# Layer 0: the output parts are turned whole and added by one VectorE instruction, instead of multiplied by a folded identity

## The chip, the core and the metric

The kernel runs on one core of one Trainium2 chip. A core has TensorE (matrix products, results into PSUM), VectorE (DVE), ScalarE (ACT), GpSimd (POOL), SyncE (SP, which here issues DMAs) and 16 DMA engines. Each engine works through its own list of instructions in order; semaphores connect them. The metric is the device time of one execution in microseconds (us); lower is better. The kernel before took 770.31 us (median of 3 runs, 770.26 to 773.26).

## The reference

`x` is 2048 x 256 in fp32, `adj` a sparse 2048 x 2048 matrix of 0 and 1 with a full diagonal. Two layers run one after the other, each with a residual and a normalisation of the rows:

```python
# layer 0: attention with 8 heads of 32 columns, keys x2, values v
scores = einsum('hnd,hmd->hnm', q * 32 ** -0.5, k)
attn   = softmax(where(adj > 0, scores, -9e15), axis=-1)
x      = layernorm(x + einsum('hnm,hmd->hnd', attn, vv))
# layer 1: similarity of rows, masked, softmax
Wh  = x @ W.T
sim = Wh @ Wh.T / (norms * norms.T + 1e-8)
out = layernorm(x + softmax(where(mask, sim, -inf), axis=1) @ Wh)
```

## The kernel before

**Steps.** Layer 0 is 64 steps: 8 heads times 8 blocks of 256 rows. Heads 0 and 1 are interleaved by halves (`BLOCKS`), then heads 2 to 7 follow, 8 steps each. In step k, TensorE computes the scores of steps k+1 and k+2, turns (transposes) the probabilities of step k and multiplies the turned probabilities of step k-1 with the values; the other engines do what belongs between. The order of the work in a step is written out by hand, one string for each engine:

- TensorE, `PE_ORDER`: `V0 V1 V2 V3 S12 T0 T1 T2 S13 T3 T4 F T5 P S20 T6 T7 S21`. `V` are quarters of the value product (L694), `S` score units of two 128x512 matmuls (L623; `S12` is unit 2 of step k+1), `T` groups of four 128x128 transposes into one of three banks `turn_ps` (L643), `F` is `finish` (L647 to L656), `P` is eight transposes that prepare half of a later head (L603 to L606).
- ScalarE, `ACT_ORDER`: `C0 C1 O0 C2 C3 C4 C5 E0 C6 C7 E1`. `C` copies a turned group to `pt` (L890), `O` copies the output bank to `o_part` (`take_o`, L896), `E` is the exponential of a 128x2048 tile, with its sum (L882).
- VectorE, `DVE_ORDER`: `M0 M1 C1 M2 M3 F0 P0 C5 C6 C7`. `M` masks a score unit, finds the running extreme and moves it to `prob` (L1077), `C` are the copies that `DVE_UNITS` gives to VectorE (L1104; two or three of C1, C5, C6 and C7 in a step), `F` is `finish` (L1107 to L1119), `P` the cast of a prepared half (L1097).

**Slots.** Score units, prepared halves and finished outputs share two PSUM slots `score_ps[:, 0 or 1, :]` of 1024 fp32 each, in turn. `UNITS` lists them in the order of use; unit n may be filled once unit n-2 is emptied (`take_unit`, semaphore `unit_emptied`, raised by VectorE). In an even step the list is S12, S13, F, then P where there is one, S20, S21. So F's slot is used again by S21 in a step without P, and by S20 in a step with P. `F` runs in even steps from k=2 to k=62, and once more behind the loop (k=64, at the seam to layer 1): 32 calls. `P` runs in steps 0, 1, 11, 12 and then in 18, 20, 26, 28, 34, 36, 42, 44, 50 and 52.

**The finished output.** A value product has 32 columns for each head, so it would fill a quarter of the array's columns. L694 gives each of four groups of key tiles its own 32 partitions of `o_ps`: the output of a row block is there four times, as partial sums over a quarter of the key tiles each, stacked in groups g of 32 partitions (partition g*32+d holds column d). After two steps `o_ps` holds 512 rows; ScalarE copies it to `o_part` (128 x 512, four parts of 128 rows), and `finish` on TensorE turns each part and adds up its four groups in one product with `fold`, a 128x32 matrix of four 32x32 identities stacked. The slot then holds 4 x 32 finished columns, and `finish` on VectorE takes the reciprocals of the row sums (L1111) and multiplies them in on the way to `attn` (L1116), which empties the slot. `fold` is made at the start on POOL, from `ident`, by three additions (L524, L527), ahead of small constants for which TensorE's warming transposes (L700) wait.

Of the kernel before, what the change touches and what calls it, by code (L numbers as in the profile page):

```python
# [41 lines left out]
ALU = mybir.AluOpType  # L42
ACT = mybir.ActivationFunctionType

P = 128
# [8 lines left out]
def build(nc, x, adj, x2, v, W, out):  # L54
    N, D = x.shape
    HD = D // HEADS
# [3 lines left out]
    QT = 2  # L60
# [24 lines left out]
    def head_of(s):  # L85
        return BLOCKS[s][0]

    def tile_of(s):

        return BLOCKS[s][1] * QT  # L90
# [22 lines left out]
    def unit(*key):  # L113

        n = UNITS.index(key)
        return n % 2, n
# [34 lines left out]
    with ExitStack() as ctx:  # L151
        def sb(name, shape, dt=F32):
            return ctx.enter_context(nc.sbuf_tensor(name, shape, dt))

        def sem(name):
            return ctx.enter_context(nc.semaphore(name))


        score_ps = ctx.enter_context(nc.psum_tensor("score_ps", [P, 2, CH], F32))
# [4 lines left out]
        mask = sb("mask", [P, NT, N], BF16)  # L164
        ident = sb("ident", [P, P])
        sum_cols = sb("sum_cols", [P, 2, 2])
        fold = sb("fold", [P, HD])
        wt = sb("wt", [P, KT, D])
        attn = sb("attn", [P, NT, D])
        prob = sb("prob", [P, 4, N])  # L170
# [10 lines left out]
        with ExitStack() as layer0:  # L181
            def sb0(name, shape, dt=F32):
                return layer0.enter_context(nc.sbuf_tensor(name, shape, dt))
# [7 lines left out]
            o_part = sb0("o_part", [P, 2 * QB])  # L191
# [21 lines left out]
        first_k, first_q, far_q = sem("first_k"), sem("first_q"), sem("far_q")  # L213
        const_made = sem("const_made")
        const_step = sem("const_step")
        fold_step = sem("fold_step")
        replicated = sem("replicated")
        hi_made = sem("hi_made")
        parts_made = sem("parts_made")
# [58 lines left out]
        def head_cols(h):  # L278
            return slice(h * HD, (h + 1) * HD)
# [76 lines left out]
        def released(n):  # L356

            return n - E_LEAD if keys_of(n) // CT == block_of(n) else last_use(n)[1] - 1 - SIM_LEAD
# [5 lines left out]
        for n in SIMS:  # L364
            i = min(holders, key=lambda i: (-NT, i) if holders[i] is None else (released(holders[i]), i))
# [115 lines left out]
        def _(pool):  # L481
# [39 lines left out]
                                                ALU.subtract).then_inc(parts_made, 1)  # L521

            pool.wait_ge(const_made, 1)
            nc.gpsimd.tensor_tensor(fold[:], ident[:, 0:HD], ident[:, HD:2 * HD], ALU.add).then_inc(fold_step, 1)  # L524
            for g in (2, 3):
                pool.wait_ge(fold_step, g - 1)
                nc.gpsimd.tensor_tensor(fold[:], fold[:], ident[:, g * HD:(g + 1) * HD], ALU.add).then_inc(fold_step, 1)  # L527
            nc.gpsimd.memset(sum_cols[:], 0.0).then_inc(const_step, 1)
            pool.wait_ge(const_step, 2)
            nc.gpsimd.memset(sum_cols[:, 0, 0:1], 1.0).then_inc(const_made, 1)  # L530
# [31 lines left out]
            for c in range(CHUNKS):  # L562
                for ot in range(KT):
                    pool.wait_ge(lo_taken, KT * c + ot + 1)
                    cols = slice(c * CC, (c + 1) * CC)
# [19 lines left out]
        def _(pe):  # L585
            def take_unit(n):

                if isinstance(n, int) and n < 2:
                    return
                pe.wait_ge(unit_emptied, n - 1)  # L590
# [56 lines left out]
            def finish(slot, n, pairs):  # L647

                take_unit(n)
                if pairs == 2:  # L650
                    pe.wait_ge(fold_step, 3)
                pe.wait_ge(o_taken, pairs)
                for i in range(2 * QT):
                    mm = pe.matmul(score_ps[:, slot, i * HD:(i + 1) * HD], o_part[:, i * P:(i + 1) * P], fold[:],
                                   start=True, stop=True)
                mm.then_inc(unit_filled, 1)  # L656

            def step(k):
                def T(u):
                    turn(k, u)  # L660

                def V(g):
                    if g == 0 and k % 2 == 1:
                        pe.wait_ge(o_taken, (k - 1) // 2 + 1)
                    pv_body(k - 1, g)

                def S(dk, c):
                    if k + dk < STEPS:
                        scores(k + dk, c, *unit("qk", k + dk, c))

                def F():
                    if k % 2 == 0:
                        finish(*unit("fin", k), k // 2 + 1)

                def prepare():
                    if k in PREPS:
                        h, i = PREPS[k]
                        prep(i, *unit("prep", k), (h - 1) * 4 + i * 2 + 2)

                for op in PE_ORDER.split():  # L680
                    kind, args = op[0], [int(a) for a in op[1:]]
                    {"T": T, "V": V, "S": S, "F": F, "P": prepare}[kind](*args)
# [30 lines left out]
            for it in range(KT):  # L713
                for ot in range(KT):
                    mm = pe.transpose(turn_ps[2][:, it * D + ot * P:it * D + (ot + 1) * P],
                                      w_raw[:, ot, it * P:(it + 1) * P], ident[:])
# [72 lines left out]
            def seam(ops):  # L789
                for op in ops:  # L790
                    if op == "fin":
                        for g in range(PVG):
                            pv_body(STEPS - 1, g)
                        finish(FIN_SLOT, FIN_UNIT, STEPS // 2 + 1)
                        continue
                    kind, c = op[0], int(op[1])
                    if kind == "x":
                        if c < 2:
                            pe.wait_ge(unit_emptied, FIN_UNIT + c)
                        else:  # L800
                            pe.wait_ge(x1_copied, c - 1)
                    {"x": seam_x, "w": seam_w, "v": seam_v, "m": seam_m}[kind](c)
# [259 lines left out]
        def _(dve):  # L1062
# [44 lines left out]
            def finish(k):  # L1107

                slot, n = unit("fin", k)
                r0 = ((k - 2) % 4) * QT  # L1110
                nc.vector.reciprocal(inv_sum[:], row_sum[:, r0:r0 + 2 * QT]).then_inc(inv_made, 1)  # L1111
                dve.wait_ge(unit_filled, n + 1)
                dve.wait_ge(inv_made, k // 2)
                t0 = tile_of(k - 2)
                cols = head_cols(head_of(k - 2))
                nc.vector.tensor_tensor(attn[:, t0:t0 + 2 * QT, cols],  # L1116
                                        score_ps[:, slot, 0:2 * QT * HD].rearrange("p (i d) -> p i d", d=HD),
                                        inv_sum[:].rearrange("p (a b) -> p a b", b=1).broadcast_to([P, 2 * QT, HD]),
                                        ALU.mult).then_inc(unit_emptied, 1)  # L1119

            def step(k):
                for op in DVE_ORDER.split():
                    kind, i = op[0], int(op[1])
                    if kind == "M" and k + 1 < STEPS:
                        if head_of(k + 1) == 0 and i % 2 == 0 and tile_of(k + 1) + i // 2 in DVE_MASKS:
                            make_mask(tile_of(k + 1) + i // 2)
                        mask_scores(k + 1, i)
                    elif kind == "F" and k % 2 == 0:
                        finish(k)
                    elif kind == "P" and k in PREPS:  # L1130
                        prep(k)
                    elif kind == "C" and by_dve(k, i):
                        copy(k, i)
# [33 lines left out]
            for k in range(1, STEPS):  # L1167
                step(k)
                if k in LN_STEPS:
                    row_stats(LN_STEPS.index(k))  # L1170
            finish(STEPS)


# [156 lines left out]
```

## Time and profile before

| | before |
|---|---|
| device time, median of 3 runs | 770.31 us |
| the profiled execution, its own time | 772.22 us |
| its span, from first to last instruction | 770.4 us |
| TensorE busy, weight loads busy | 723.4 us (94%), 580.4 us (75%) |
| VectorE busy | 601.7 us (78%) |
| ScalarE busy | 565.6 us (73%) |
| POOL busy | 168.0 us (22%) |
| mean granted clock of TensorE | 0.989 |
| products of L654, matmul busy and weight load busy | 31.5 us, 31.1 us |
| multiplication of L1116, busy | 9.3 us |

The page gives the whole span; layer 0 ends at about 555 us. Busy matmuls overlap their weight loads (PE and PEld), and both are in order, so where TensorE never waits, the starts of the loads show its stream. A time in order of start, with what an engine waited for in brackets, shows who released whom.

### The profile page before, as it was taken

Reading aid. Unit: us, or ns where it says so; the run is one execution under the profiler, and the core shown is the slowest. Engines: PE = TensorE matmul, PEld = TensorE weight load, DVE = VectorE, ACT = ScalarE, POOL = GpSimd, SP = SyncE. Lnnn points to the kernel's source line nnn. Section 1 sums busy time; section 2 is a strip of 40 time slices with the busy share of each in tenths; the row PEclk is TensorE's granted clock in tenths of the full one; section 3 lists DMA queues with packets and bytes.
Section 4 is the critical chain, followed back from the end, with each engine's and each line's share of the span. In section 5 each row is a group of like instructions: output and inputs, shape, how many; then the busy total and the mean of one; then the engine's idle time right before and its main releaser. Section 6 shows DMA issues by size and latency. Waiting matters only on the chain. (4 is left out here: it accounts for less than half of the span.)

```text
span 770.4 us, 16389 instructions
## 1 busy us (share of the span) xinstructions
PE 723.4 (94%) x6248; PEld 580.4 (75%) x6248; DVE 601.7 (78%) x1059; ACT 565.6 (73%) x860; POOL 168.0 (22%) x206
## 2 busy tenths in 40 slices
PE   6869999999999999999999999998986999989895
PEld 5647777778778777787787887876655998978785
DVE  5968888888887888888888879888555768767666
ACT  4739898888888989888888988898659744525111
POOL 4129981101100200110110000014571221212121
PEclk9989999999999999999999999999998999999999
DMA  9983417502340270261132022675300000000000
GB/s 278 291 210 110 161 60 193 97 15 56 92 114 3 62 187 15 56 180 27 31 84 109 15 57 55 124 138 124 56 1 0 1 2 28 1 12 18 1 28 28
DMA packets 97372, 60.04 MB, mean 78 GB/s; under 512 B 85264, under 2 KB 89616, under 8 KB 95248
## 3 DMA queue, kind: packets, MB, share of 16 engines
q1 hardware_dynamic: 95232, 58.73, 30.3%
q8 instruction: 51, 0.84, 0.5%
q10 hardware_dynamic: 2064, 0.26, 0.3%
q14 instruction: 25, 0.20, 0.1%
HBM read 25.43 MB, written 10.49 MB: 47 GB/s over the span
## 5 line engine op out<-in xcount | busy, mean ns | idle before, releaser
L643 PE MATMUL turn_ps<-ident,prob 128*128 128x128 f32 x2048 | 260.8, 273 | 0.4 <-ACT pt L890 0.4
L882 ACT ACTIVATE prob<-prob,neg_max 128x2048 f32<-128x2048 f32 x128 | 257.6, 2020 | 0.8 <-DVE neg_max L1077 0.8
L643 PEld LDWEIGHTS turn_ps<-ident,prob 128*128 128x128 f32 x2048 | 237.0, 142 | 26.3 <-ACT pt L890 0.6
L890 ACT COPY pt<-turn_ps 128x512 f32<-128x512 f32 x360 | 193.8, 603 | 74.6 <-PE turn_ps L643 73.9
L623 PE MATMUL score_ps<-k_hl,q_hl 128*128 128x512 f32 x512 | 183.7, 440 | 14.2 <-DVE neg_max L1077 7.0
L1077 DVE CUSTOM_DVE_ANT_0 prob<-score_ps,mask,neg_max 128x1024 f32<-128x1024 f32 x128 | 164.3, 1284 | 31.3 <-PE score_ps L623 17.2
L1077 DVE CUSTOM_DVE_ANT_0 prob<-score_ps,mask 128x1024 f32<-128x1024 f32 x128 | 155.7, 1217 | 0.7 <-PE score_ps L623 0.4
L1104 DVE COPY pt<-turn_ps 128x512 f32<-128x512 f32 x152 | 99.5, 685 | 33.5 <-PE turn_ps L643 31.4
L694 PE MATMUL o_ps<-pt,raw_v 128*32 128x256 f32 x2048 | 125.3, 386 | 0.0
L623 PEld LDWEIGHTS score_ps<-k_hl,q_hl 128*128 128x128 f32 x512 | 77.2, 190 | 46.4 <-DVE neg_max L1077 31.7
L694 PEld LDWEIGHTS o_ps<-pt,raw_v 128*32 128x32 f32 x2048 | 60.3, 110 | 57.2 <-issue 24.6
L842 PE MATMUL turn_ps<-wn_hl,e_hl 128*128 128x258 f32 x558 | 79.3, 287 | 6.2 <-DVE e_hl L1236 5.0
L842 PEld LDWEIGHTS turn_ps<-wn_hl,e_hl 128*128 128x128 f32 x558 | 73.3, 189 | 12.7 <-POOL e_hl L580 6.0
L580 POOL TENSOR_SCALAR e_hl<-squares 128x512 fp32r<-128x512 f32 x64 | 39.7, 620 | 140.3 <-DVE squares L1226 129.5
L1028 ACT ACTIVATE prob<-prob 128x512 f32<-128x512 f32 x40 | 25.3, 631 | 56.3 <-DVE prob L1214 56.3
L1236 DVE TENSOR_TENSOR e_hl<-squares,e_hl 128x512 fp32r<-128x512 f32 x64 | 44.1, 689 | 28.5 <-POOL e_hl L580 28.5
L826 PE MATMUL score_ps<-w_hl 128*128 128x512 f32 x240 | 64.6, 408 | 1.4 <-DVE norm_bc L1192 0.7
L517 POOL TENSOR_SCALAR parts<-raw_q 128x256 fp32r<-128x256 f32 x14 | 5.7, 404 | 266.9 <-PE score_ps L604 246.6
L500 POOL TENSOR_SCALAR mask<-adj_in 128x512 bf16<-128x512 int32 x28 | 53.8, 1922 | 33.2 <-DVE mask L1085 31.1
L826 PEld LDWEIGHTS score_ps<-w_hl 128*128 128x128 f32 x240 | 44.6, 197 | 10.0 <-DVE squares L1226 1.2
L1214 DVE TENSOR_TENSOR prob<-score_ps,prob 128x512 f32<-128x512 f32 x40 | 27.5, 687 | 16.8 <-PE score_ps L826 16.8
L548 POOL TENSOR_TENSOR attn<-attn,x_raw 128x1024 f32<-128x1024 f32 x4 | 9.5, 2381 | 110.1 <-DVE attn L1116 110.1
(125 smaller groups left out, 598.8 us busy)
## 6 DMA issues: line engine op xcount, KB each, us to landing
adj_in<-in_adj SPq DMA_DIRECT2D x12, 1024.0 KB, 6.6
mask_kept<-mask SPq DMA_DIRECT2D x16, 512.0 KB, 4.3
q_hl<-stage SPq DMA_DIRECT2D x56, 128.0 KB, 2.4
k_hl<-stage SPq DMA_DIRECT2D x56, 128.0 KB, 2.5
attn<-in_adj SPq DMA_DIRECT2D x4, 1024.0 KB, 9.8
raw_q<-in_x SPq DMA_DIRECT2D x8, 256.0 KB, 6.3
raw_v<-in_v SPq DMA_DIRECT2D x8, 256.0 KB, 3.4
x_raw<-in_x SPq DMA_DIRECT2D x1, 2048.0 KB, 9.6
```

What stands on the lines that cost most here:

```text
L500: nc.gpsimd.tensor_scalar(mask[:, t, cols], adj_buffers[adj_buffer(t)][:, cols], 0.0, MASKED, ALU.is_le, ALU.mult).then_inc(pool_mask_made, 1)
L580: nc.gpsimd.tensor_scalar(e_hl[:, 0, n % ESLOTS, :], kept_e(n), 1.0, 0.0, ALU.mult, ALU.add).then_inc(e_hi_made, 1)
L623: mm = pe.matmul(score_ps[:, slot, i * 512:(i + 1) * 512], q_hl[b][:, t * P:(t + 1) * P], k_hl[b][:, c0:c0 + 512], start=True, stop=True)
L643: mm = pe.transpose(turn_ps[bank_of(s, u)][:, j * P:(j + 1) * P], prob[:, (s % 2) * QT + i, (g * TG + j) * P:(g * TG + j + 1) * P], ident[:])
L694: mm = pe.matmul(o_ps[HD * q:HD * q + HD, s % 2, :], raw[b][2][:, j, :], pt[:, j, :], start=(g == 0 and s % 2 == 0), stop=(g == PVG - 1), ...
L826: mm = pe.matmul(sim_bank(n), w_hl[:, a, kt, keys], w_hl[:, q, kt, block_], start=(m == 0), stop=(m == len(terms) - 1))
L842: mm = pe.matmul(wh_bank[i][:, 0:D + 2], e_hl[:, a, n % ESLOTS, i * P:(i + 1) * P], wn_hl[:, w, tk, :], start=(tk == 0 and m == 0), stop=( ...
L882: nc.scalar.activation(prob[:, slot, :], prob[:, slot, :], ACT.Exp, bias=neg_max[:, r, 1:2], scale=-1.0, accum_out=row_sum[:, r:r + 1]).th ...
L890: nc.scalar.copy(pt[:, g * TG:(g + 1) * TG, i * P:(i + 1) * P], turn_ps[bank_of(s, u)][:].rearrange("p (a b) -> p a b", a=TG)).then_inc(ac ...
L1077: nc.vector.tensor_tensor_reduce(out=prob[:, (s % 2) * QT + i, h * CH:(h + 1) * CH], in0=score_ps[:, slot, :], in1=mask[:, t, h * CH:(h + ...
L1104: nc.vector.tensor_copy(pt[:, g * TG:(g + 1) * TG, i * P:(i + 1) * P], turn_ps[bank_of(s, u)][:].rearrange("p (a b) -> p a b", a=TG)).then ...
L1236: nc.vector.tensor_tensor(e_hl[:, 1, n % ESLOTS, :], kept_e(n), e_hl[:, 0, n % ESLOTS, :].bitcast(F32), ALU.subtract).then_inc(e_lo_made, 1)
```

## The change

In `finish` on TensorE, the four products with `fold` become four full transposes by the 128x128 `ident`. Each writes 128 columns instead of 32, so that the slot's first 512 columns hold, for each of the four parts i, the four groups g of 32 columns side by side. In `finish` on VectorE one `tensor_reduce` reads these 512 columns with g as the innermost axis (a step of 32 elements), adds the four groups, and writes the 128 sums to columns 512 to 639 of the same slot. The multiplication then waits for the reduction (semaphore `folded`) and reads from there. It empties the slot as before. `fold`, its three additions on POOL, its semaphore and TensorE's wait for it are gone.

```diff
-        fold = sb("fold", [P, HD])
...
-        fold_step = sem("fold_step")
+        folded = sem("folded")
...
             pool.wait_ge(const_made, 1)
-            nc.gpsimd.tensor_tensor(fold[:], ident[:, 0:HD], ident[:, HD:2 * HD], ALU.add).then_inc(fold_step, 1)
-            for g in (2, 3):
-                pool.wait_ge(fold_step, g - 1)
-                nc.gpsimd.tensor_tensor(fold[:], fold[:], ident[:, g * HD:(g + 1) * HD], ALU.add).then_inc(fold_step, 1)
             nc.gpsimd.memset(sum_cols[:], 0.0).then_inc(const_step, 1)
...
                 take_unit(n)
-                if pairs == 2:
-                    pe.wait_ge(fold_step, 3)
                 pe.wait_ge(o_taken, pairs)
                 for i in range(2 * QT):
-                    mm = pe.matmul(score_ps[:, slot, i * HD:(i + 1) * HD], o_part[:, i * P:(i + 1) * P], fold[:],
-                                   start=True, stop=True)
+                    mm = pe.transpose(score_ps[:, slot, i * P:(i + 1) * P], o_part[:, i * P:(i + 1) * P], ident[:])
                 mm.then_inc(unit_filled, 1)
...
                 cols = head_cols(head_of(k - 2))
-                nc.vector.tensor_tensor(attn[:, t0:t0 + 2 * QT, cols],
-                                        score_ps[:, slot, 0:2 * QT * HD].rearrange("p (i d) -> p i d", d=HD),
+                total = score_ps[:, slot, 512:512 + 2 * QT * HD].rearrange("p (i d) -> p i d", d=HD)
+                nc.vector.tensor_reduce(total, score_ps[:, slot, 0:512].rearrange("p (i g d) -> p i d g", g=4, d=HD),
+                                        mybir.AxisListType.X, ALU.add).then_inc(folded, 1)
+                dve.wait_ge(folded, k // 2)
+                nc.vector.tensor_tensor(attn[:, t0:t0 + 2 * QT, cols], total,
                                         inv_sum[:].rearrange("p (a b) -> p a b", b=1).broadcast_to([P, 2 * QT, HD]),
                                         ALU.mult).then_inc(unit_emptied, 1)
```

## Rows read from the trace of the kernel before

**Rows 1.** Stretches: busy us (and instructions) of each engine, TensorE's clock, DMA.

```profile
118.00:540.00 422.00, 419.09 (x4026) 327.82 (x4026) 357.00 (x616) 370.24 (x525) 33.06 (x48) 1.00 0.36 83
```

**Rows 2.** Grouped lines: count | busy us, mean ns of one | idle before, releaser.

```profile
L643 PEld LDWEIGHTS turn_ps<-ident,prob 128*128 128x128 f32 x2048 | 237.0, 142 | 26.3 <-ACT pt L890 0.6 <-issue 0.4
...
L1104 DVE COPY pt<-turn_ps 128x512 f32<-128x512 f32 x152 | 99.5, 685 | 33.5 <-PE turn_ps L643 31.4
...
L654 PE MATMUL score_ps<-fold,o_part 128*128 128x32 f32 x256 | 31.5, 267 | 1.2 <-ACT o_part L896 0.8 <-DVE neg_max L1077 0.3
L654 PEld LDWEIGHTS score_ps<-fold,o_part 128*128 128x128 f32 x256 | 31.1, 192 | 2.2 <-issue 1.2 <-DVE neg_max L1077 0.9
...
L1097 DVE CAST stage<-score_ps 128x1024 fp32r<-128x1024 f32 x14 | 17.1, 1224 | 19.1 <-PE score_ps L604 12.3 <-DMA k_hl<-stage 6.9
```

**Rows 3.** Weight loads in order of time, k=38: start, us, what, [idle before].

```profile
346.13 0.97 PEld L654 LDWEIGHTS score_ps<-fold,o_part 128*128 128x128 f32 x8
346.94 0.50 PEld L643 LDWEIGHTS turn_ps<-ident,prob 128*128 128x128 f32 x4
347.41 0.30 PEld L623 LDWEIGHTS score_ps<-k_hl,q_hl 128*128 128x128 f32 x2
...
348.75 0.30 PEld L623 LDWEIGHTS score_ps<-k_hl,q_hl 128*128 128x128 f32 x2
...
351.28 0.30 PEld L623 LDWEIGHTS score_ps<-k_hl,q_hl 128*128 128x128 f32 x2 [0.41 <-issue]
```

**Rows 4.** VectorE in order of time, the same step.

```profile
346.95 0.17 DVE L1111 RECIPROCAL inv_sum<-row_sum 128x4 f32<-128x4 f32 x1
347.25 0.29 DVE L1116 TENSOR_TENSOR attn<-score_ps,inv_sum 128x128 f32<-128x128 f32 x1
347.72 0.69 DVE L1104 COPY pt<-turn_ps 128x512 f32<-128x512 f32 x1 [0.18 <-PE turn_ps L643]
...
349.23 1.21 DVE L1077 CUSTOM_DVE_ANT_0 prob<-score_ps,mask 128x1024 f32<-128x1024 f32 x1
```

**Rows 5.** Matmuls in order of time, the same step.

```profile
346.23 0.98 PE L654 MATMUL score_ps<-fold,o_part 128*128 128x32 f32 x8
347.05 0.63 PE L643 MATMUL turn_ps<-ident,prob 128*128 128x128 f32 x4
```

**Rows 6.** Weight loads in order of time, k=34, a step with preparation.

```profile
313.35 0.50 PEld L643 LDWEIGHTS turn_ps<-ident,prob 128*128 128x128 f32 x4
313.82 0.90 PEld L604 LDWEIGHTS score_ps<-ident,parts 128*128 128x128 f32 x8
314.70 0.30 PEld L623 LDWEIGHTS score_ps<-k_hl,q_hl 128*128 128x128 f32 x2
...
316.28 0.30 PEld L623 LDWEIGHTS score_ps<-k_hl,q_hl 128*128 128x128 f32 x2 [0.22 <-DVE stage L1097]
```

**Rows 7.** VectorE in order of time, k=34.

```profile
313.66 0.29 DVE L1116 TENSOR_TENSOR attn<-score_ps,inv_sum 128x128 f32<-128x128 f32 x1
315.01 1.23 DVE L1097 CAST stage<-score_ps 128x1024 fp32r<-128x1024 f32 x1 [1.05 <-PE score_ps L604]
```

**Rows 8.** Waits of weight loads, 130 to 500 us: total us, times, longest.

```profile
PEld score_ps L623 <- DVE neg_max L1077: 16.5, 40, 0.4
```

**Rows 9.** VectorE in order of time, k=40, where it has C6 and C7.

```profile
364.39 1.29 DVE L1104 COPY pt<-turn_ps 128x512 f32<-128x512 f32 x2 [1.08 <-PE turn_ps L643]
```

**Rows 10.** Weight loads in order of time, k=10.

```profile
117.24 0.97 PEld L654 LDWEIGHTS score_ps<-fold,o_part 128*128 128x128 f32 x8 [0.55 <-DVE neg_max L1077]
...
118.71 0.30 PEld L623 LDWEIGHTS score_ps<-k_hl,q_hl 128*128 128x128 f32 x2 [0.15 <-DVE neg_max L1077]
```

**Rows 11.** The chain that ended last, end of layer 0: start, us, what.

```profile
543.17 1.95 ACT prob L882 x2
...
554.55 4.83 POOL attn L553 x4
```

**Rows 12.** POOL in order of time, at the start.

```profile
1.61 0.25 POOL L524 TENSOR_TENSOR fold<-ident 128x32 f32<-128x32 f32 x1
```

## The prediction

> **What bounds the kernel now.** I read the stretch table first [rows 1]: between 118 and 540 us TensorE is busy for 419 of 422 us with the clock fully granted, VectorE for 357, ScalarE for 370. Layer 0 is a stream of TensorE instructions, and an instruction taken out of it shortens it, unless the wait behind it was about to bind. Next the grouped lines [rows 2], for what each instruction costs; then, in order of time, TensorE's weight loads and VectorE in one even step without a head preparation (k=38, 341 to 349 us) [rows 3 to 5] and one with it (k=34, 307 to 316 us) [rows 6, 7]. Weight loads show the stream best: in a full stream the distance from one group's first load to the next group's is the group's price. The group of L654 runs from 346.13 to 346.94. The reader is also to see the 0.41 us ahead of the scores S12: it is put down to "issue" at 351.28 [rows 3] and, equally long, to VectorE's neg_max in 40 others of this stretch [rows 8]. So it is TensorE's own, and VectorE doesn't bind there; but it is close.
>
> **TensorE's part.** A `finish` before is 4 products of a 128x128 part with the 128x32 `fold`. The trace has 256 matmuls and 256 loads of it in 32 calls, so each product is issued as two pairs, 8 pairs a call [rows 2]. After, it is 4 transposes by `ident`, one pair each, as in L643 (2048 pairs for 64 steps x 8 units x 4). Price of the 8 pairs: 346.94 - 346.13 = 0.81 us. Price of 4 transposes: 347.41 - 346.94 = 0.47 us [rows 3]; with preparation 313.82 - 313.35 = 0.47 too [rows 6]. Four times as many columns move, but half as many loads, and the loads set the pace. Saving: 0.34 us a call, of which I count 0.33. The matmuls themselves are over 0.98 - 0.63 = 0.35 us sooner [rows 5].
>
> **VectorE's part.** Added are a reduction that reads 512 fp32 of PSUM per partition, in steps of 32 elements, and writes 128 to PSUM, and a wait of the multiplication for it. No row shows a reduction or such a step. Nearest are the copy of 128x512 out of PSUM, 685 ns, and the cast of 128x1024, 1224 ns [rows 2]; between them lie 512 elements at 1.05 ns. So the floor is 512 x 1.05 = 0.54 us, and if each strided element cost twice that, 0.685 + 0.54 = 1.22 us. I take 0.685: the same input, and an output that is smaller. The Trainium skill, "VectorE: DVE Perf Modes", under its rules for kernel authors calls the reduction the slowest VectorE operation and advises against it on a hot path; its cycle table for PSUM (120 cycles and one per element, at 0.96 GHz) would make an estimate of 0.66 us of it, and 0.3 us less of the whole sum.
>
> The reciprocal stays. Today it runs from 346.95 to 347.12 and the multiplication starts 0.13 later [rows 4]. After, the reduction starts right behind the reciprocal, at about 347.08 (two neighbouring copies take 1.29 and not 1.37 [rows 9]), ends at 347.77, and 0.13 later the multiplication starts, to end at 348.19 instead of 347.54. So the slot is released later by a = 0.65 us. All 32 reductions are 22 us of VectorE work, and what hides them is the question.
>
> **Cover without preparation.** Behind the multiplication on VectorE are queued the copies C5 to C7, then M0, whose end releases the next step's S12. On TensorE, S21 waits for the slot. S21 loads at 348.75 [rows 3] and would start 0.33 sooner, at 348.42; the slot is free at 348.19 and a hand-over of about 0.05 (the cast's end at 316.24 against S21's load at 316.28 [rows 6, 7]). 0.18 us are left. C5 moves from 347.72 to 348.2, C6 ends at about 349.55, M0 (1.21, and its accumulator) near 350.75, and S12 wants it at 351.28 - 0.33 = 350.95 [rows 3, 4]. It holds. Where VectorE has C6 and C7, the copies today wait 1.08 us for TensorE anyway [rows 9]. So such a step gives 0.33. If this cover were gone, each call would cost 0.65 on the path instead.
>
> **Cover with preparation** (11 calls: k=12, 18, 20, 26, 28, 34, 36, 42, 44, 50, 52). Here S20 waits for the slot: today it loads at 314.70, the multiplication being over at 313.95 [rows 6, 7]. After: slot free at 313.95 + 0.65 + 0.05 = 314.65, against a stream that is there at 314.37. So the stream stands for 0.28. But S21 of such a step waits 0.22 today for the cast of the prepared part [rows 6], and that cast waits 1.05 for the transposes ahead of it [rows 7]; these come 0.33 sooner, so the cast ends at 315.91. From S20 to S21 the stream needs 316.28 - 0.22 - 314.70 = 1.36. S21 comes at the later of 314.65 + 1.36 = 316.01 and 315.91 + 0.05 = 315.96: 0.27 sooner than 316.28. So such a step gives 0.27.
>
> **Calls without a gain.** k=2 and k=10: VectorE also makes a mask in the step, and L654 and S20 both wait for VectorE [rows 10]; TensorE's saving becomes waiting there. k=62: the end of layer 0 hangs on ScalarE's exponentials [rows 11], which don't wait for this call. The last call (k=64), at the seam, ends some 0.3 us later in all, but the chain runs past it, through POOL's normalisation until 559.4 us [rows 11]. The POOL instructions that made `fold` (the first 0.25 us [rows 12]) hold back only the warming transposes; the first work of TensorE waits for a DMA's data. No other queue is passed. All nothing.
>
> **Sum.** 31 calls in the loop: 17 x 0.33 + 11 x 0.27 + 3 x 0 = 5.6 + 3.0 = 8.6 us less. The profiled execution took 772.2 us (span 770.4), so it would take 763.6; the median of the three runs, 770.31, is 1.9 below it, and gives 761.7. Layer 1 is untouched.
>
> **Rivals.**
> 1. *The reduction or its hand-over is dearer, a = 1.0.* S20 of the preparing steps is then free at 315.00 and S21 comes at 316.36: no gain, a loss of 0.08, in 11 calls (0.9). Without preparation S21 comes at 348.59: 0.16 us sooner, 17 times (2.7), if M0 follows. Together 1.8 less: 768.5. For it: only 0.18 us of cover; no row shows this instruction. Against: for VectorE's copy and cast over PSUM the count of elements explains the price. 0.13.
> 2. *Slower: strided elements at twice the price, a = 1.19.* The place is S20 and what follows it in the preparing steps. S20 at 315.19, S21 at 316.55, 0.27 later than today, x 11 = 3.0. Without preparation S21 at 348.78, 0.03 later, x 17 = 0.5; k=2 and k=10, where nothing is gained on TensorE and the masks leave VectorE no room, 0.3 each. Together 4.1 more: 774.4. It decides from a = 0.92 in the preparing steps and 1.16 in the others. For it: the step of 32 elements. Against: 1.05 ns for each fp32 is slow enough that a step need not show. 0.09. The Trainium skill, "Advanced Engine Details and Errata", PSUM Cachelines, wants neighbouring pairs of fp32 in PSUM and names matmuls as what suffers otherwise; no row shows VectorE reading PSUM in steps.
> 3. *The change doesn't do what it says:* a transposed part holds the stream as long as a folded one, 0.8 us. The reduction stays under most of its cover, and S20 of the preparing steps slips by at most 0.05: 770 to 771. Against: 0.47 in two places of the trace. 0.05.
>
> The forecast has 0.73.
>
> **Range and chances.** Faster by over 0.5% (under 766.5; 0.5% is about what a measurement of this kernel can tell) are the forecast and the cheaper part of rival 1: 0.77. Within 0.5%: the rest of rival 1, and rival 3: 0.13. Slower: rival 2 and what else would come out above: 0.10. The forecast's own bounds: 0.34 in all 31 calls, 10.5 less, 759.8; 0.2 in the preparing steps and 0.25 in the others, 6.5 less, 763.8. With the cheaper part of rival 1 the range is 759.5 to 767.5.
>
> **What the profile after would show.** L654 with 128 transposes and 128 loads, and 0.47 us from its first load to the next group's; a reduction of 0.65 to 0.72 us, 32 times; VectorE's busy time up by some 22 us; TensorE as busy as before in the loop; even steps without preparation shorter by 0.33 and with it by 0.27, S20 in the latter waiting some 0.3 for the multiplication and S21 no more for the cast. Wrong would be: a reduction of over 0.9 us, S21 waiting for the multiplication in steps without preparation, an M0 that comes so late that S12's 0.41 grows, or a granted clock under 1 in the loop.

## The result and the profile after

The changed kernel takes 763.1 us (median of 4 runs, 762.33 to 765.45) beside 770.87 us for the kernel before: a ratio of 0.9895, with a 95% interval of 0.9875 to 0.9914. Five further runs on another chip gave 0.9903 (0.9887 to 0.9919). Faster by about 1%, then; 761.7 was forecast, and 759.5 to 767.5 as the range. The profiled execution took 763.5 us, with a span of 761.7; over that span VectorE is busy for 622.0 us instead of 601.7 and TensorE for 715.7 instead of 723.4. One of the four executions of e5 below took 822.28 us at a mean granted clock of 0.844, while every other execution had 0.98 or more, and it is left out of e5's time.

First the loop of layer 0 as a stretch (columns as in [rows 1], 8 us shorter because the stage is):

```profile
118.00:532.00 414.00, 409.65 (x3918) 317.00 (x3911) 372.46 (x639) 368.99 (x525) 34.58 (x49) 1.00 0.36 82
```

TensorE still fills it (409.65 of 414 us, at full clock), and VectorE has more to do in less time: 372.46 where it was 357.00. Then the grouped lines that answer to [rows 2]:

```profile
L1109 DVE TENSOR_REDUCE score_ps<-score_ps 128x128 f32<-128x512 f32 x32 | 22.4, 699 | 5.3 <-PE score_ps L647 1.6 <-DVE inv_sum L1103 0.5
L647 PE MATMUL score_ps<-ident,o_part 128*128 128x128 f32 x128 | 19.3, 273 | 1.1 <-ACT o_part L888 0.8 <-DVE neg_max L1069 0.3
...
L647 PEld LDWEIGHTS score_ps<-ident,o_part 128*128 128x128 f32 x128 | 14.9, 142 | 1.8 <-issue 1.2 <-DVE neg_max L1069 0.6
```

There are 128 pairs instead of 256, with weight loads of 142 ns instead of 192, and 32 reductions of 699 ns. Now the same two steps as in the prediction. Weight loads without a preparation, k=38, beside [rows 3]:

```profile
339.84 0.47 PEld L647 LDWEIGHTS score_ps<-ident,o_part 128*128 128x128 f32 x4
340.28 0.47 PEld L638 LDWEIGHTS turn_ps<-ident,prob 128*128 128x128 f32 x4
340.81 0.30 PEld L618 LDWEIGHTS score_ps<-k_hl,q_hl 128*128 128x128 f32 x2
...
342.15 0.30 PEld L618 LDWEIGHTS score_ps<-k_hl,q_hl 128*128 128x128 f32 x2
...
344.68 0.30 PEld L618 LDWEIGHTS score_ps<-k_hl,q_hl 128*128 128x128 f32 x2 [0.41 <-DVE neg_max L1069]
```

From the call's first load to S21 it is 2.31 us, where it was 348.75 - 346.13 = 2.62, and S20 and S21 wait for nothing. On VectorE the multiplication of this step is over at 341.97, 0.18 ahead of S21's load:

```profile
341.68 0.29 DVE L1112 TENSOR_TENSOR attn<-score_ps,inv_sum 128x128 f32<-128x128 f32 x1
```

With a preparation, k=34, beside [rows 6]:

```profile
306.69 0.47 PEld L647 LDWEIGHTS score_ps<-ident,o_part 128*128 128x128 f32 x4
...
307.65 0.86 PEld L599 LDWEIGHTS score_ps<-ident,parts 128*128 128x128 f32 x8
308.87 0.30 PEld L618 LDWEIGHTS score_ps<-k_hl,q_hl 128*128 128x128 f32 x2 [0.36 <-DVE attn L1112]
...
310.21 0.30 PEld L618 LDWEIGHTS score_ps<-k_hl,q_hl 128*128 128x128 f32 x2
```

S20 stands 0.36 us until the multiplication has freed the slot, and S21 no longer waits for the cast (0.22 in [rows 6]). VectorE in the same step, beside [rows 7]:

```profile
307.51 0.17 DVE L1103 RECIPROCAL inv_sum<-row_sum 128x4 f32<-128x4 f32 x1
307.79 0.70 DVE L1109 TENSOR_REDUCE score_ps<-score_ps 128x128 f32<-128x512 f32 x1
308.53 0.29 DVE L1112 TENSOR_TENSOR attn<-score_ps,inv_sum 128x128 f32<-128x128 f32 x1
308.78 1.22 DVE L1089 CAST stage<-score_ps 128x1024 fp32r<-128x1024 f32 x1
```

The 1.05 us ahead of the cast are gone: reduction and multiplication lie in them.

**Where the time went.** The first weight load of each call is a mark that both kernels have, so the distance between neighbouring marks can be compared step pair by step pair. In us, from the call at the left to the next; the columns e1 to e9 are the experiments below:

```text
from call (kind)               before   after   e1     e2     e3     e4     e9
k=40 (no preparation)          15.67    15.36   15.35  15.67  15.83  15.36  15.35
k=38 (no preparation)          15.77    15.47   15.46  15.78  15.94  15.46  15.46
k=34, 36, 42, 44 (preparation) 16.79    16.57   16.42  16.79  17.17  16.58  16.42
k=2 (a mask on VectorE)        15.85    15.42   15.86  15.86  16.35  15.85  15.52
k=10 (a mask on VectorE)       16.98    16.97   16.98  16.97  17.45  16.97  16.99
k=12 (preparation)             16.79    16.69   16.80  16.80  17.18  16.83  16.43
k=48                           15.67    15.60   15.36  15.67  15.84  15.59  15.35
k=62 to 64                     12.08    12.08   12.09  12.09  12.45  12.09  12.08
sum, k=4 to k=62               472.5    465.1   463.4  472.5  480.3  465.3  463.0
```

So 7.4 us of the 8.7 in span come out of the loop between k=4 and k=62: 16 pairs that gain 0.32 each, 0.07 from k=48 and about 0.21 for each of the 11 calls with a preparation. The rest stands outside: the call at k=2 comes at 52.10 us instead of 53.68, the pair from k=2 is 0.43 shorter, and 0.7 is given back behind the last call. The 0.43 is no part of the change: in two more profiles of the kernel after (e7 and e11) this pair takes 15.87. Both ends are taken up with the last experiments.

### The profile page after: what moved, and what is told of

Read it like the earlier page. It is cut to its first block and busy times, and to the rows that moved or that the text cites. A ratio compares the mean times of both kernels' runs of the same rounds, so it can differ in the third digit from the quotient of the medians.

```text
span 761.7 us, 16162 instructions
## 1 busy us (share of the span) xinstructions
PE 715.7 (94%) x6120; PEld 568.6 (75%) x6120; DVE 622.0 (82%) x1091; ACT 565.8 (74%) x860; POOL 165.9 (22%) x203
## 5 line engine op out<-in xcount | busy, mean ns | idle before, releaser
L618 PE MATMUL score_ps<-k_hl,q_hl 128*128 128x512 f32 x512 | 185.7, 445 | 12.1 <-DVE neg_max L1069 6.8
```

The lines of the kernel that those rows point to most:

```text
L618: mm = pe.matmul(score_ps[:, slot, i * 512:(i + 1) * 512], q_hl[b][:, t * P:(t + 1) * P], k_hl[b][:, c0:c0 + 512], start=True, stop=True)
```

## The experiments

**e1, the transposes without the sum: what does VectorE's part cost?**

```diff
-                total = score_ps[:, slot, 512:512 + 2 * QT * HD].rearrange("p (i d) -> p i d", d=HD)
-                nc.vector.tensor_reduce(total, ...).then_inc(folded, 1)
-                dve.wait_ge(folded, k // 2)
+                total = score_ps[:, slot, 0:512].rearrange("p (i c) -> p i c", i=2 * QT)[:, :, 0:HD]
```

> The kernel after without the reduction: the multiplication reads the first of the four groups of columns alone, so three quarters of each sum are left out of the output. TensorE's list is that of the kernel after. My theory (TensorE's stream gives 0.32 us a call, and only the 11 steps with a preparation lose something to the reduction): from one call to the next 0.32 us less than before in steps without preparation, as in the kernel after, and also 0.32 with preparation, where the kernel after has 0.22. So 1.1 to 1.5 us faster than the kernel after, some 9 less than before inside the loop. Rival (the preparing steps are held by TensorE or by the cast, not by the reduction): 0.22 in the preparing steps here too, and the time of the kernel after.

Measured: 761.81 us, ratio 0.9869 (0.9843 to 0.9895). Pairs without a preparation are those of the kernel after, to 0.02, but for k=2 and k=48. Those with one gain 0.37 instead of 0.22. Weight loads of e1 at k=34:

```profile
306.10 0.47 PEld L647 LDWEIGHTS score_ps<-ident,o_part 128*128 128x128 f32 x4
...
307.06 0.85 PEld L599 LDWEIGHTS score_ps<-ident,parts 128*128 128x128 f32 x8
307.89 0.30 PEld L618 LDWEIGHTS score_ps<-k_hl,q_hl 128*128 128x128 f32 x2
...
309.47 0.30 PEld L618 LDWEIGHTS score_ps<-k_hl,q_hl 128*128 128x128 f32 x2 [0.21 <-DVE stage L1089]
```

S20 comes 1.79 us behind the call, not 2.18. So the 22 us of reductions cost the loop 465.1 - 463.4 = 1.7 us: 0.15 in each of the preparing pairs but k=12, 0.24 at k=48, and nothing in the rest. At k=12 e1 is 0.11 slower than the kernel after, for a reason of its own: the cast waits 1.06 us there for the DMA that empties `stage`, and 0.22 in the kernel after. The rival is out.

**e2, the fold kept and the sum added: is the reduction hidden by itself?**

```diff
+                nc.vector.tensor_reduce(score_ps[:, slot, 512:512 + 2 * QT * HD].rearrange("p (i d) -> p i d", d=HD),
+                                        score_ps[:, slot, 0:512].rearrange("p (i g d) -> p i d g", g=4, d=HD),
+                                        mybir.AxisListType.X, ALU.add).then_inc(folded, 1)
+                dve.wait_ge(folded, k // 2)
                 nc.vector.tensor_tensor(attn[:, t0:t0 + 2 * QT, cols],
```

> The kernel before with the reduction added on VectorE ahead of the multiplication, which waits for it; its sums aren't used. TensorE's list is that of before. My theory: the reduction lies under cover by itself: the slot is free at most 0.05 us after S20 wants it with a preparation, and 0.4 before S21 without: 770.3 to 771.5, so 0 to 0.1% slower than before. Rival (the 22 us of new VectorE work are partly paid wherever VectorE is close behind, as in its M0 ahead of S12): 0.2 us or more in each of 28 calls, 776 or more.

Measured: 770.83 us, ratio 0.9997 (0.9983 to 1.0011), and every pair as before to 0.01 us. VectorE of e2 at k=34, beside [rows 7]:

```profile
313.08 0.70 DVE L1117 TENSOR_REDUCE score_ps<-score_ps 128x128 f32<-128x512 f32 x1
313.81 0.29 DVE L1121 TENSOR_TENSOR attn<-score_ps,inv_sum 128x128 f32<-128x128 f32 x1
314.42 1.23 DVE L1098 CAST stage<-score_ps 128x1024 fp32r<-128x1024 f32 x1 [0.32 <-PE score_ps L605]
```

32 x 0.70 = 22 us of new work and no time: the wait ahead of the cast shrinks from 1.05 to 0.32. The rival is out. At TensorE's old pace all of it was covered; it is the faster stream that lays part of it bare.

**e3, the sum made twice: how much cover is left?**

```diff
+                for c in (640, 512):
+                    nc.vector.tensor_reduce(score_ps[:, slot, c:c + 2 * QT * HD]..., ...).then_inc(folded, 1)
-                dve.wait_ge(folded, k // 2)
+                dve.wait_ge(folded, 2 * (k // 2))
```

> The kernel after with the reduction made twice (the second time into other columns), the multiplication waiting for both: VectorE's new cost is doubled, TensorE's list unchanged. My theory (0.2 us of cover left without a preparation, none with one): the slot is free 0.7 us later; S21 without preparation comes 0.5 to 0.57 later (17 calls, 9 us), S20 with preparation 0.7 later (11 calls, 7.7), k=2 and k=10 some 0.5 each. 17 to 18 us slower than the kernel after, 780 to 781, over 1% slower than before. Rival (VectorE has 2.5 us idle in two steps, and the order gives way): less than 6 us slower than the kernel after.

Measured: 780.9 us, ratio 1.0117 (1.0095 to 1.0139), 15.2 us more than the kernel after from k=4 to k=62. Weight loads of e3, S20 at k=34 and S21 at k=38:

```profile
319.02 0.30 PEld L618 LDWEIGHTS score_ps<-k_hl,q_hl 128*128 128x128 f32 x2 [0.96 <-DVE attn L1114]
...
353.36 0.30 PEld L618 LDWEIGHTS score_ps<-k_hl,q_hl 128*128 128x128 f32 x2 [0.45 <-DVE attn L1114]
```

The two reductions of a call take 1.30 us together, 0.60 more than one. Of those 0.60 all 0.60 go through with a preparation (17.17 - 16.57), and 0.48 without one: 0.12 were left there. A second reduction of the same kind turns a gain of 1% into a loss of 1.2%. The rival is out.

**e4, the sum over neighbouring columns: does the step cost anything?**

```diff
-  score_ps[:, slot, 0:512].rearrange("p (i g d) -> p i d g", g=4, d=HD)
+  score_ps[:, slot, 0:512].rearrange("p (i d g) -> p i d g", g=4, d=HD)
```

> The kernel after with the reduction over four neighbouring columns, not over four groups with a step of 32: it adds wrong columns, so the output isn't the reference's. It measures the price of the step alone. My theory (512 elements at 1.05 ns whatever the step): 0.70 us each as in the kernel after, the same time. Rival (a step breaks pairs of fp32 in PSUM and costs something): under 0.6 us each, and the preparing steps gain 0.1 each, 1 us in all.

Measured: 763.21 us, ratio 0.989 (0.9859 to 0.9922). The grouped line of e4:

```profile
L1109 DVE TENSOR_REDUCE score_ps<-score_ps 128x128 f32<-128x512 f32 x32 | 22.4, 699 | 5.3 <-PE score_ps L647 1.6 <-DVE inv_sum L1103 0.5
```

699 ns either way: a step of 32 fp32 in PSUM costs VectorE nothing here, and that was rival 2 of the prediction. The Trainium skill, "Advanced Engine Details and Errata", PSUM Cachelines, wants every two consecutive fp32 of PSUM side by side for the best throughput; for this VectorE instruction the measurement shows no price of doing otherwise.

**e6, the reduction frees the slot.** If the preparing steps lose to the slot's late release, a sum that goes to SBUF can release it 0.3 us sooner. The multiplication was moved behind the cast, off the way.

```diff
-    DVE_ORDER = "M0 M1 C1 M2 M3 F0 P0 C5 C6 C7"
+    DVE_ORDER = "M0 M1 C1 M2 M3 F0 P0 G0 C5 C6 C7"
...
+                nc.vector.tensor_reduce(o_sum[:], ...).then_inc(unit_emptied, 1)
...
+            def scale_out(k):
...
+                nc.vector.tensor_tensor(attn[:, t0:t0 + 2 * QT, cols], o_sum[:], ...).then_inc(scaled, 1)
```

> The kernel after with the sums written to SBUF instead of PSUM, so that the reduction itself frees the slot, and the multiplication moved behind the cast of a prepared half; POOL's residual waits for the multiplications by a semaphore of its own. My theory (the 11 preparing steps lose their share to the late release of the slot, and a release of PSUM 0.3 us sooner gives it back): from call to call 16.42 to 16.45 with preparation instead of 16.58, the 15.35 and 15.46 of the others unchanged, 1.5 to 2 us less than the kernel after, 761.3 or so. Rival (the reduction's length alone holds them): 16.55 or more, and the time of the kernel after.

Measured: 767.23 us, ratio 0.9939 (0.9925 to 0.9953), slower than the kernel after, which has 764.68 and 0.9903 on the same chip (e7). The pairs without a preparation are unchanged (k=48 is at 15.36); those of k=50 and k=52 are at 16.42 and 16.44, as I had expected, but those of k=18 to 44 at 16.91 and 17.00. VectorE of e6 at k=34:

```profile
310.14 0.66 DVE L1106 TENSOR_REDUCE o_sum<-score_ps 128x128 f32<-128x512 f32 x1
311.32 1.23 DVE L1090 CAST stage<-score_ps 128x1024 fp32r<-128x1024 f32 x1 [0.52 <-PE score_ps L600]
312.46 0.86 DVE L1116 TENSOR_TENSOR attn<-o_sum,inv_sum 128x128 f32<-128x128 f32 x1
313.25 1.28 DVE L1097 COPY pt<-turn_ps 128x512 f32<-128x512 f32 x2
```

And POOL of e6 at the same time:

```profile
312.44 0.74 POOL L520 TENSOR_TENSOR parts<-raw_q,parts 128x256 fp32r<-128x256 f32 x1
313.14 0.79 POOL L520 TENSOR_TENSOR parts<-raw_k,parts 128x256 fp32r<-128x256 f32 x1
```

The multiplication now has two inputs in SBUF, and takes 0.86 us instead of 0.29. It begins 0.02 behind a POOL instruction of two SBUF inputs, and ends 0.14 behind that one's end; POOL's next is itself 0.79 instead of the 0.74 that it takes in the kernel after. It is so in all nine steps from k=12 to k=44 (0.76 to 0.86). At k=50 and k=52 no further head's parts are made, POOL is idle, and it takes 0.28. The Trainium skill, "SBUF — State Buffer", Who interferes with whom, says that a VectorE instruction with two SBUF inputs contends with a GpSimd one that reads SBUF, while a reduction doesn't. The trace agrees in these steps, with 0.86 against 0.28, and a reduction that overlaps a POOL mask (k=2 to k=8) takes 0.66 like the others. But not every overlap costs: in e6 and e9 six multiplications that start 0.66 to 1.47 us into a POOL mask of 1.92 us (L500, one SBUF input) take 0.29, and only one that starts 0.02 behind the mask's start takes 0.74. So the idea was right and its place wrong.

**e9, the same with the multiplication back in its place.**

```diff
-    DVE_ORDER = "M0 M1 C1 M2 M3 F0 P0 G0 C5 C6 C7"
+    DVE_ORDER = "M0 M1 C1 M2 M3 F0 G0 P0 C5 C6 C7"
```

> As e6 (the sums go to SBUF and the reduction frees the slot), but the multiplication stays directly behind the reduction, ahead of the cast. In e6 it stood behind the cast, took 0.86 us there in the steps in which POOL works on the next head's parts, and 0.28 to 0.29 elsewhere. My theory (VectorE's two-operand SBUF instruction waited for POOL's; placed before the prepared half is even there, it meets no POOL work): 0.29 us each, 16.42 to 16.45 us from call to call with preparation, the others unchanged, 1.5 to 2 us less than the kernel after, a ratio to the kernel before of 0.987. Rival (the sums in SBUF cost something in themselves): 16.58 or more with preparation, no gain over the kernel after.

Measured: 762.58 us (5 runs), ratio 0.9881 (0.9861 to 0.9902). VectorE of e9 at k=34, and below it the weight loads:

```profile
307.88 0.66 DVE L1106 TENSOR_REDUCE o_sum<-score_ps 128x128 f32<-128x512 f32 x1
308.57 0.29 DVE L1116 TENSOR_TENSOR attn<-o_sum,inv_sum 128x128 f32<-128x128 f32 x1
309.06 1.22 DVE L1090 CAST stage<-score_ps 128x1024 fp32r<-128x1024 f32 x1 [0.19 <-PE score_ps L600]
```

```profile
308.75 0.30 PEld L619 LDWEIGHTS score_ps<-k_hl,q_hl 128*128 128x128 f32 x2
...
310.33 0.30 PEld L619 LDWEIGHTS score_ps<-k_hl,q_hl 128*128 128x128 f32 x2 [0.21 <-DVE stage L1090]
```

S20 waits no more, the preparing pairs take 16.42, and k=4 to k=62 take 463.0 us: 2.1 less than the kernel after. It is 0.4 less even than e1, nearly all of it at k=12, where e1's cast waited for the DMA. In whole executions the 2.1 are little more than the spread (0.9881 against 0.9895 and 0.9903, intervals overlapping), so the gain over the kernel after is shown in the loop and only likely in the total. Of the versions with the whole sum it has the shortest loop.

**e5, e7, e8 and e10 to e12: the stretch ahead of the first call.** I had expected nothing there, and the kernel after was 1.6 us ahead. The change takes POOL's three additions out of it, so e5 puts them back (though not TensorE's wait for them, nor the products with `fold`):

```diff
+            nc.gpsimd.tensor_tensor(fold[:], ident[:, 0:HD], ident[:, HD:2 * HD], ALU.add).then_inc(fold_step, 1)
+            for g in (2, 3):
+                pool.wait_ge(fold_step, g - 1)
+                nc.gpsimd.tensor_tensor(fold[:], fold[:], ident[:, g * HD:(g + 1) * HD], ALU.add).then_inc(fold_step, 1)
             nc.gpsimd.memset(sum_cols[:], 0.0).then_inc(const_step, 1)
```

> The kernel after, with POOL's three additions for fold put back at the start (nothing reads it). It tests the stretch ahead of the first call (k=2), where the kernel after is 1.6 us ahead of the one before and I had expected nothing. Theory A (the order in which the DMAs of this stretch are served differs from run to run, and the additions do nothing): the first call anywhere between 51.5 and 53.7 us, the time within 0.2% of the kernel after. Theory B (the additions hold back the start, 0.87 us at the warming transposes, and that goes through): the first call at 53 us or later, and 1 to 1.5 us more than the kernel after.

> The kernel after once more, for a narrow ratio and a second profile. Both theories of the first stretch expect the ratio of 0.989 to 0.990. Theory A: the first call at another time than 52.1, by up to 1 us. Theory B: at 52.1 within 0.3.

> The kernel before once more, for a second profile. Theory A of the first stretch: the first call between 52 and 54.5 us. Theory B: at 53.3 to 53.9, over 1 us behind the kernels without POOL's additions.

> The kernel of e5 once more, for a second time of its first call (52.8 us in e5). Theory A of the first stretch (run to run differences of the DMAs): anywhere from 51.5 to 54. Theory B (POOL's additions cost about a microsecond): 53 or more, not below the kernel after of the same chip.

> The kernel after, a third profile of the first stretch: 51.5 to 52.7 us for the first call by either theory; over 53 would speak for A.

> The kernel before, a third profile of the first stretch (53.7 and 54.0 us so far). Theory A: under 53 is as likely as not. Theory B: 53 to 54.

Measured: 763.5 us for e5 (median of three, ratio 0.989, 0.9867 to 0.9913), 764.68 for e7 (0.9903), and 773.46, 765.68, 763.89 and 773.84 us for the single runs e8, e10, e11 and e12. The start of the first call's first load, in us, by chip:

```text
                    products with fold   transposes, additions   transposes, no additions
before and after    53.68 (before)                               52.10 (after)
chip of e1 to e4    53.08 (e2)                                   51.58 52.62 51.84 (e1, e3, e4)
chip of e5 to e8    54.02 (e8)           52.79 (e5)              52.61 52.62 (e6, e7)
chip of e9 to e12   54.37 (e12)          52.98 (e10)             53.15 53.19 (e9, e11)
```

Without the additions the warming transposes start at 2.00 us and with them at 2.87. But on its own chip e5 is 0.2 behind the kernels without them, and e10 0.2 ahead, where theory B wanted about a microsecond, so theory B falls. The difference is there before the first call: a cast of VectorE starts at 44.33 us in the kernel before and at 42.31 in the kernel after, and it waits for a DMA, VectorE's longest wait in the first 130 us of the kernel before:

```profile
DVE stage L1097 <- DMA k_hl<-stage: 6.9, 1, 6.9
```

The kernel after spreads over 1.1 us there from profile to profile, and theory A accounts for that much. It doesn't account for the kernels with the products being last in every row of the table, 0.5 to 1.6 us behind the next; why these DMAs land later there stays open.

**The seam.** In layer 1 the profiles show one more difference that is none. The chain behind the last step, of the kernel before and of the kernel after:

```profile
567.75 3.44 PE turn_ps L758 x8
...
590.13 7.14 PE score_ps L826 x18
```

```profile
558.30 5.13 PE turn_ps L750 x8
...
582.38 5.91 PE score_ps L818 x18
```

The same eight matmuls take 3.44 us at a granted clock of 1.00 or 5.13 at 0.67 on average, and the same eighteen 7.14 at 0.58 or 5.91 at 0.72. In the slower eight of the kernel after the clock stands at 0.50, the lower level of 1.2 GHz, from 559 to 561 us; TensorE had waited 2.67 us for VectorE shortly before, until 557.24. Two more profiles of each kernel have 5.13 and 4.26 (before) and 3.44 and 3.43 (after) for the eight, so either kernel has both, and the difference in the single span is noise of 1 to 2 us and no part of the change.

## Why the prediction was right, point by point

- **TensorE's stream is the bound, and the call's price is its loads.** Right. 8 pairs 0.81 us, 4 transposes 0.44. I had 0.47 for these and a saving of 0.33; measured 0.31 to 0.32 without a preparation, since the scores behind the next group come a little later (0.53 behind it, where it was 0.47).
- **The reduction costs 0.685 us and a = 0.65.** It costs 0.699, close to the 0.685 of a copy of the same input, and a = 0.72: the multiplication ends 2.13 us behind the call's first load, where it was 1.41. Two hand-overs were mis-sized, in opposite directions. The reduction doesn't start ahead of the reciprocal's end but 0.11 behind it, and the multiplication follows it at 0.04, not 0.13.
- **Cover without a preparation: holds, by 0.18.** Right in 16 of the 17 steps. e1 shows the reduction to be free there, and e3 that 0.12 us were left; the 0.06 that is missing goes with an a that is 0.07 larger. k=48 is the exception, below.
- **Cover with a preparation: S20 waits 0.28, S21 comes 0.27 sooner.** The mechanism is right, the term was too large: S20 waits 0.36, S21 comes 0.22 sooner, the difference being that of a. Without any reduction it would have been 0.37 (e1), more than the 0.33 that I had as the ceiling.
- **k=2, k=10 and k=62 gain nothing.** Right for k=10 (16.97 against 16.98 up to the next call), k=62 (12.08 and 12.08) and k=2 (15.85 against 15.87 in e7 and e11).
- **k=12 and k=48, not foreseen.** From k=12 to the next call the three profiles of the kernel after take 16.69, 16.58 and 16.90, against 16.79 before: the cast there waits up to 0.43 us for a DMA, where I had let it wait for TensorE alone. k=48 gains only 0.07, and it shows what I had named as a sign of being wrong, S21 waiting for the multiplication in a step without preparation:

```profile
420.72 0.70 DVE L1109 TENSOR_REDUCE score_ps<-score_ps 128x128 f32<-128x512 f32 x1 [0.46 <-DVE inv_sum L1103]
```

```profile
421.80 0.30 PEld L618 LDWEIGHTS score_ps<-k_hl,q_hl 128*128 128x128 f32 x2 [0.22 <-DVE attn L1112]
```

  The reduction starts 0.46 us behind the reciprocal instead of 0.11, in all three profiles of the kernel after and in e4, and not in e9, where it writes to SBUF. What delays it stays open.
- **The sum.** 8.6 forecast, and all of it in the loop. The loop gave 7.4 from k=4 to k=62. The medians differ by 7.8 and the ratio says 8.1, as the start of the kernel adds about a microsecond whose cause is open. So the total is nearer to the forecast than its steps are, and that is luck: the loop gave 1.2 less than forecast, and the start, on which I hadn't counted, made up for part of it.
- **Rivals.** The price of the step (rival 2) is measured and is nothing (e4). The dearer reduction (rival 1) has some truth, a being 0.07 larger. Rival 3 is refuted by 0.44 against 0.81. The place that rival 2 named as the one that decides, S20 of the preparing steps, is the right one: in e3 the slot comes 0.60 later, so a = 1.32. By the prediction's own limits (0.92 and 1.16) that is a loss of 0.40 in a preparing step and of 0.16 in another; e3 loses 0.38 (17.17 against 16.79) and 0.17 (15.94 against 15.77).

## What to carry to other kernels

Price a TensorE instruction in a full stream by the distance between weight loads, not by columns: here four full transposes took 0.44 us and four narrow fp32 products, which are issued as two pairs each, 0.81. Work moved to a second engine is free only up to the idle time ahead of its next wait, and that idle time shrinks as the first engine gets faster; here the cover was 1.05 us ahead of a cast, and 22 us of new work cost 1.7. Where such work holds a shared buffer, let the first reader release it, and look what another engine does to SBUF at the place to which the rest is moved.

## What the runs showed of the hardware

- A reduction of 128x512 fp32 from PSUM takes 699 ns to PSUM and 660 to 661 to SBUF, and the 699 are the same with a step of 32 elements and with neighbours (e4). Into SBUF it starts 0.08 us ahead of the reciprocal's end, into PSUM 0.11 behind it (e6 and e9 against the kernel after). I hadn't expected the destination to matter: it is 0.2 us of the slot's time.
- A VectorE multiplication of 128x128 with both inputs in SBUF takes 0.28 to 0.29 us with POOL idle, and 0.76 to 0.86 where it starts 0.02 to 0.12 us behind the start of a POOL subtraction of 0.74 us with two SBUF inputs (nine steps of e6). Well inside a POOL mask with one SBUF input it takes 0.29.
- Eight fp32 matmuls at the seam took between 3.43 us (granted clock 1.00) and 5.13 (0.67 on average) in profiles of the same two kernels.
